# A graph network on eight cores: fewer warm-up products, and half of the adjacency split for three rounded products in layers 1 and 2

**Profile.** How to read it: one execution, slowest core, us unless ns; L and a number is a source line. 1 busy time by engine, 2 the same in 40 slices (tenths; PEclk the granted TensorE clock), 3 DMA queues, 4 the chain that set the end, 5 groups by cost and what they waited for, 6 DMA issues and landing times.

```text
span 172.6 us, 2314 instructions; the slowest of 8 cores (171.8 to 172.6 us)
## 1 busy us (share of the span) xinstructions
PE 162.1 (94%) x738; PEld 106.9 (62%) x738; DVE 107.3 (62%) x284; ACT 76.1 (44%) x143; POOL 61.7 (36%) x87
## 2 busy tenths in 40 slices
PE   6999999997999999999999899999999999999922
PEld 6985677896445554456557644864587558565811
DVE  3821459899988978778816663484257426632793
ACT  3550448996272131405036721753176137513640
POOL 1720143341372035702733551209336403740220
PEclk9999999999999999999999999999999999999995
DMA  5998899920000160000000000000000000000011
GB/s 169 221 302 251 266 295 306 345 121 4 0 0 0 45 198 4 0 4 0 0 0 0 0 4 0 0 0 0 0 0 4 0 0 2 2 4 0 0 61 61
DMA packets 5056, 11.50 MB, mean 67 GB/s; under 512 B 562, under 2 KB 1074, under 8 KB 5044
## 3 DMA queue, kind: packets, MB, share of 16 engines
q1 hardware_dynamic: 5040, 11.35, 21.4%
q10 hardware_dynamic: 4, 0.00, 0.0%
HBM read 10.83 MB, written 0.52 MB: 66 GB/s over the span
## 4 chain that ended last, share of the span: by engine, by line
PE 85%; issue 4%; DVE 3%; ACT 2%; POOL 2%; POOLq 1%; DVEq 0%; ACTq 0%
PE bank L454 20%; PE bank L579 20%; PE bank L409 7%; PE bank L405 6%; PE bank L406 6%; PE bank L413 6%; PE bank L419 5%; PE bank L436 3%; PE bank L559 1%; PE bank L498 1%; DVE gru_work L1018 1%; PE bank L502 1%; PE bank L499 1%; PE bank L477 1%; PE bank L474 1%
## 5 line engine op out<-in xcount | busy, mean ns | idle before, releaser
L1122 POOL TENSOR_TENSOR gru_work<-gru_work,h 128x512 f32<-128x512 f32 x10 | 12.9, 1286 | 37.3 <-ACT gru_work L784 37.3
L1088 POOL TENSOR_TENSOR rstd<-vareps,neghalf 128x2 f32<-128x2 f32 x20 | 14.5, 732 | 30.3 <-DVE vareps L884 17.7
L454 PE MATMUL bank<-adj_raw,cb 128*128 128x512 f32 x48 | 21.5, 593 | 0.0
L579 PE MATMUL bank<-edges,gn_lo 128*128 128x512 fp8e4 x80 | 20.5, 379 | 0.3 <-DVE gn_lo L1033 0.3
L579 PE MATMUL bank<-edges,gn_hi 128*128 128x512 fp8e4 x80 | 20.6, 380 | 0.2
L993 DVE SCALAR_TENSOR_TENSOR s_lo<-bank,s_hi 128x512 fp32r<-128x512 f32 x10 | 6.9, 692 | 18.9 <-ACT s_hi L764 18.9
L454 PEld LDWEIGHTS bank<-adj_raw,cb 128*128 128x128 f32 x48 | 8.9, 190 | 9.4 <-issue 8.9
L454 PE MATMUL bank<-adj_raw,h 128*128 128x512 f32 x32 | 14.4, 592 | 0.0
L579 PEld LDWEIGHTS bank<-edges,gn_lo 128*128 128x128 f16 x80 | 7.7, 98 | 10.0 <-DVE gn_lo L1033 0.8
L764 ACT ACTIVATE s_hi<-bank 128x512 fp32r<-128x512 f32 x10 | 6.0, 598 | 17.8 <-PE bank L579 17.8
L405 PE MATMUL bank<-h_hi,w_hi 128*128 128x512 f32 x32 | 13.8, 432 | 0.0
(11 more groups left out here) (123 smaller groups left out, 339.8 us busy)
## 6 DMA issues: line engine op xcount, KB each, us to landing
adj_raw<-in_adjT SPq DMA_DIRECT2D x16, 256.0 KB, 8.6
rows<-in_adj SPq DMA_DIRECT2D x8, 512.0 KB, 10.1
gru_work<-in_weights SPq DMA_DIRECT2D x1, 704.0 KB, 14.8
gru_work<-in_weights SPq DMA_DIRECT2D x2, 256.0 KB, 8.9
x_and_cols<-in_x SPq DMA_DIRECT2D x1, 266.0 KB, 2.7
x_and_cols<-in_x SPq DMA_DIRECT2D x1, 256.0 KB, 3.2
rms_b<-in_lines SPq DMA_DIRECT2D x1, 256.0 KB, 9.8
out<-x_and_cols SPq DMA_DIRECT2D x1, 256.0 KB, 2.6
```

The source lines that it names most:

```text
L454: last = pe.matmul(GATHER[c][:, :], (cb, inner, cb)[layer][:, m, :], adj_raw[:, c, m, :], start=(m == 0), stop=(m == KT - 1))
L579: last = pe.matmul(P_S[c][:, :], piece[:, m, :], edges[:, m, half(c)], start=(a == 0 and m == 0 and piece is gn_hi), stop=(a == 1 and m == ...
L1088: pool.tensor_tensor(rstd[j][:, ts], vareps[j][:, ts], neghalf[:, ts], ALU.pow).then_inc(rstd_done[j], 1)
L1122: pool.tensor_tensor(z_t[:, c, :], z_t[:, c, :], h[:, half(c)], ALU.mult).then_inc(old_part_done, 1)
```

**Old kernel.**

| | before |
|---|---|
| median of the timed runs | 181.55 us (176.61 to 182.08) |
| time of the profiled execution | 174.38 us |
| its span | 172.6 us |
| TensorE busy | 162.1 us (94%) |
| VectorE busy | 107.3 us (62%) |
| ScalarE busy | 76.1 us (44%) |
| GpSimd busy | 61.7 us (36%) |
| share of TensorE in the chain that ended last | 85% |
| share of the gather's full matmuls (L454) in that chain | 20% |
| share of the warm-up products (L419) in that chain | 5% |

**Computes.**

```
h = relu(layernorm(x));  x = x + L0(h, adj)   # (eps*h + adj@h) @ W1 + b1, rmsnorm, silu, @ W2 + b2
h = relu(layernorm(x));  x = x + L1(h, adj)   # g = layernorm(h)*gamma + beta
                                              # h + relu((adj@g) @ W_rel + b_rel + g @ W_root)
h = relu(layernorm(x));  x = x + L2(h, adj)   # adj @ (h @ weight) + bias
h = relu(layernorm(x));  x = x + L3(h, adj)   # 5 steps: m = h @ weight[l];  agg = (adj != 0)^T @ m
                                              #          h = gru_cell(agg, h)
```

**Change tried.**

- 14 warm-up products instead of 24.
- New tiles `adjT_hi`, `adjT_lo` hold the rounded part and the remainder of the half c = 0 of the transposed adjacency. ScalarE writes the first (eight copies of 128 x 512), VectorE the second (eight subtractions), six of each while layer 0 runs and two at its end.
- In layers 1 and 2 the layer's input is split in the same way into `fn_hi` (ScalarE, 128 x 256 a part) and `fn_lo` (GpSimd). The gather of the half c = 0 is then three rounded products a tile; the half c = 1 stays a full 32-bit product.
- All lists of steps are in other orders. Among them: the load of the rms weights ("broadcast 0") stands behind `cols 1 1` and no longer behind `cols 1 7`; the bias products `b1 3` and `b1 5` and with them `mlp1 3` stand earlier on TensorE; VectorE converts its first two tiles of edges later.

```diff
 PE_ORDER = [
-    "warm 24, b1 0, b1 1, b1 2, gather 0 0 0, gather 0 0 1, gather 0 0 2, diag 0, gather 0 0 3",
-    "gather 0 1 0, mlp1 0, mlp1 1, mlp1 2, gather 0 1 1, gather 0 1 2, diag 1, gather 0 1 3, hidT 0",
-    "b1 3, mlp1 3, hidT 1, b1 4, mlp1 4, b1 5, mlp1 5, mlp2 0, hidT 2, hidT 3, mlpT 0, b1 6, mlp1 6",
+    "warm 14, b1 0, b1 1, b1 2, gather 0 0 0, gather 0 0 1, gather 0 0 2, diag 0, gather 0 0 3",
+    "gather 0 1 0, mlp1 0, mlp1 1, mlp1 2, gather 0 1 1, b1 3, mlp1 3, gather 0 1 2, diag 1",
+    "gather 0 1 3, hidT 0, hidT 1, b1 4, b1 5, mlp1 4, mlp1 5, mlp2 0, hidT 2, hidT 3, mlpT 0, b1 6",
...
@@ def gather(layer, c, q)
                 if layer and q == 0:
                     pe.wait_ge(ag_lo_done[layer - 1][c], 1)
+                if layer and c == 0:
+                    k = layer % 2
+                    pe.wait_ge(fn_hi_done[layer], q + 1)
+                    if layer == 1:
+                        pe.wait_ge(adj_hi_done, 2 * q + 2)
+                    for m in part_tiles(q):
+                        pe.matmul(GATHER[c][:, :], fn_hi[:, k, m, :], adjT_hi[:, m, :],
+                                  start=(m == 0), stop=False)
+                    pe.wait_ge(fn_lo_done[layer], q + 1)
+                    for m in part_tiles(q):
+                        pe.matmul(GATHER[c][:, :], fn_lo[:, k, m, :], adjT_hi[:, m, :],
+                                  start=False, stop=False)
+                    if layer == 1:
+                        pe.wait_ge(adj_lo_done, 2 * q + 2)
+                    for m in part_tiles(q):
+                        last = pe.matmul(GATHER[c][:, :], fn_hi[:, k, m, :], adjT_lo[:, m, :],
+                                         start=False, stop=(m == KT - 1))
+                else:
...
@@ ScalarE
+            def adj_hi(m):
+                act.wait_ge(adj_in[m], 16)
+                act.activation(adjT_hi[:, m, :], adj_raw[:, 0, m, :], ACT.Copy).then_inc(adj_hi_done, 1)
+
+            def input_hi(layer, p):
+                if layer == 1:
+                    act.wait_ge(normed[2], p + 1)
+                else:
+                    act.wait_ge(relu_done, p + 1)
+                src = (None, inner, cb)[layer]
+                act.activation(fn_hi[:, layer % 2, part(p), :], src[:, part(p), :], ACT.Copy
+                               ).then_inc(fn_hi_done[layer], 1)
@@ VectorE
+            def adj_lo(m):
+                dve.wait_ge(adj_hi_done, m + 1)
+                dve.tensor_tensor(adjT_lo[:, m, :], adj_raw[:, 0, m, :], adjT_hi[:, m, :].bitcast(F32),
+                                  ALU.subtract).then_inc(adj_lo_done, 1)
@@ GpSimd
+            def input_lo(layer, p):
+                pool.wait_ge(fn_hi_done[layer], p + 1)
+                pool.tensor_tensor(fn_lo[:, layer % 2, part(p), :], (None, inner, cb)[layer][:, part(p), :],
+                                   fn_hi[:, layer % 2, part(p), :].bitcast(F32), ALU.subtract
+                                   ).then_inc(fn_lo_done[layer], 1)
```

More of the change, by code:

```diff
@@ L135, in graph_layers @@
         adj_raw = sb("adj_raw", [P, NC, KT, CH], F32)
+        adjT_hi = sb("adjT_hi", [P, KT, CH], F32R)
+        adjT_lo = sb("adjT_lo", [P, KT, CH], F32R)
+        fn_hi = sb("fn_hi", [P, 2, KT, D], F32R)
+        fn_lo = sb("fn_lo", [P, 2, KT, D], F32R)
         edges = sb("edges", [P, KT, N], F8)
@@ L297, in graph_layers @@
         relu_done = sem("relu_done")
+        adj_hi_done = sem("adj_hi_done")
+        adj_lo_done = sem("adj_lo_done")
+        fn_hi_done = [None, sem("fn_hi_done1"), sem("fn_hi_done2")]
+        fn_lo_done = [None, sem("fn_lo_done1"), sem("fn_lo_done2")]
         ag_done = [[sem(f"ag_done{i}{c}") for c in range(NC)] for i in range(3)]
@@ L440, in gather @@
             def gather(layer, c, q):
[L441 to L444, removed]
                 if layer and q == 0:
                     pe.wait_ge(ag_lo_done[layer - 1][c], 1)
[L447 to L455, removed]
+                if layer and c == 0:
[16 more added lines that the diff above has]
+                else:
+                    if layer == 2:
+                        pe.wait_ge(relu_done, q + 1)
+                    elif layer == 1:
+                        pe.wait_ge(normed[2], q + 1)
+                    for m in part_tiles(q):
+                        if layer == 0:
+                            pe.wait_ge(normed[0], m + 1)
+                            pe.wait_ge(adj_in[c * KT + m], 16)
+                        if layer == 0 and m // TC == c:
+                            last = around_diagonal(c, m)
+                            continue
+                        last = pe.matmul(GATHER[c][:, :], (cb, inner, cb)[layer][:, m, :],
+                                         adj_raw[:, c, m, :], start=(m == 0), stop=(m == KT - 1))
@@ L821, in _ @@
             run(ACT_ORDER, {
-                "b1": load_b1, "table": table,                 "norm": norm_apply, "relu3": input_relu, "gather": agg_hi, "square": square,
+                "b1": load_b1, "table": table,                 "norm": norm_apply, "relu3": input_relu,
+                "input": input_hi, "adj": adj_hi, "gather": agg_hi, "square": square,
                 "silu": silu, "hidT": hidT_hi, "mlp2": mlp_bias, "yT": y_hi_piece, "relu": conv_relu,
@@ L1068, in _ @@
                 "var": norm_var, "veps": norm_eps, "scale": norm_scale, "edge": edge, "centre": norm_centre, "affine": norm_affine,
-                 "gather": agg_lo, "bias": bias_rest, "rms": rms_norm, "hidT": hidT_lo, "x1": x1, "yT": y_lo_piece,
+                 "gather": agg_lo, "adj": adj_lo, "bias": bias_rest, "rms": rms_norm, "hidT": hidT_lo, "x1": x1, "yT": y_lo_piece,
                 "skip": add_skip, "conv": conv_add, "h0n": h0_nodes_lo, "agg": arrived_lo, "rhn": r_times_hn,
@@ L1140, in split_state @@
                                    ALU.subtract).then_inc(h_lo_done, 1)
-            run(POOL_ORDER, {"ident": identity, "power": norm_power, "msq": mean_square, "rms": rms_power, "weights": weights_lo,
+            run(POOL_ORDER, {"ident": identity, "input": input_lo, "power": norm_power, "msq": mean_square, "rms": rms_power, "weights": weights_lo,
                              "bl2": add_b_l2, "zh": old_part, "split": split_state})
```

**Predicted.** TensorE, busy 94% of the span, was taken to bound the kernel; 2.3 + 2.6 - 1.8 gave about 3.1 us off 172.6 us, 1.8%, carried from the median of 181.55 us to 178.2 us, range 172.5 to 181.6.

**After the run.** Run time went down by 0.58%.

The kernel after took 173.47 us (median of 20 runs) against 174.51 us for the kernel before (also 20). The ratio is 0.9942 with a 95% interval of 0.9916 to 0.9968: faster by 0.6%, about 1.0 us, where a gain of 1.8% was forecast. The first median of 181.55 us came from the first three of the twenty runs, which took 176.61 to 182.08 us, while sixteen of the other seventeen took 173.9 to 175.07 us; this is why the forecast of 178.2 us also sits on another level than the measured times.

A forecast was written before the change was run, and what follows sets the result against it.

The forecast's parts named there:

- Ten warm-up products fewer: Warm-up on TensorE: twenty matmul records fewer free about 3.6 us, of which 2.3 us are kept, gap filling included.
- Earlier rms weights: Start of the kernel: with an earlier fourth product they help fill gaps after the shorter warm-up, within the 2.3 us.
- Three rounded products in place of a full one: Gathers of layers 1 and 2: 0.71 us a tile against 0.88 us, 2.6 us saved over sixteen tiles.
- 1.8 us were taken back for the added subtractions: Mostly layer 1: eight more subtractions each on VectorE and GpSimd, and input copies and subtractions, cost 1.8 us.
- The danger named: Layers 1 and 2: delayed normalisation makes TensorE wait at every part, losing both gains and 2 us more: 183.6 us.
- Layer 3 is the same work, later or earlier as a whole: Layer 3: its work only shifts as a whole; the sum gives it no gain or loss of its own.

**Why the prediction was right or wrong.**

The direction was right. The size was not: 1.8% forecast, 0.6% measured (ratio 0.9942, 0.9916 to 0.9968), and the sum was made of the wrong terms. That the measured 173.47 us lies between the forecast's bounds of 172.5 and 181.6 us says little, since these came from three runs at 176.61 to 182.08 us.

**The main cause of the measured outcome** is the new order of steps in layer 3. Put alone into the kernel before, it took 172.73 us against 174.29 us, ratio 0.991 (0.9884 to 0.9936): 1.6 us, more than the whole change. In layers 0 to 2 the cheaper products gain 2.6 us, and the new order of steps and the new place of a load take them back: the eight cores began layer 3 at 81.83 us on average before and at 81.53 us after, and the last of them at 82.07 and 82.24 us.

- **Ten warm-up products fewer were counted as 2.3 us: this term failed.** With 14 instead of 24 and nothing else the kernel took 174.4 us against 174.29 us, ratio 1.001 (0.9977 to 1.0043). The warm-up ends 3.0 us sooner, not 3.6 us, since its first records take longer than its last. TensorE then waits for adjacency tiles, and for the hidden layer, whose normalisation needs rms weights that land at 23.6 us. A chain of waits that shows only TensorE says that it was busy, not that its next inputs were there.
- **Earlier rms weights were to help to fill the gaps: as made, this step cost time.** Their load is one row read 128 times. In its new place, amid the adjacency tiles, it holds up the queue: 74 to 156 GB/s from 15 to 17 us on seven cores, and the last adjacency tile waited for until 24.7 to 25.8 us, against 21.6 to 22.3 us before. With the same bytes read from 128 rows the kernel took 171.63 us against 174.29 us, ratio 0.9839 (0.9801 to 0.9877), 1.0% or 1.8 us better than the change as made. On the median of all cores it is 0.8 us; the rest goes with single cores at a lower granted clock, which the four runs with 128 rows did not have.
- **Three rounded products in place of a full one were to save 2.6 us: right in size.** With full products put back into the kernel after, it took 1.5% longer, 2.6 us. But they did not save it over the kernel before. Put alone into the kernel before, the split made it slower, ratio 1.0049 (1.0018 to 1.008), as the products that waited for GpSimd's low parts of the input came 2.9 us late in all.
- **1.8 us were taken back for the added subtractions, mostly in layer 1: near in size, wrong in cause.** What is given back is the order that makes room for the split, a term that the sum put at nothing: with full products in both, the new lists took 2.0 us more in layers 1 and 2 than the old ones (22.15 and 18.66 us against 20.64 and 18.14 us), with none of the new subtractions. 0.78 us of it is a wait for the relu of layer 1 that the old order filled with gathers. The danger named, that TensorE would wait for its input at every part, did not come: it waited neither for a low part of the input nor for VectorE's adjacency subtractions, of which two ran in layer 1.
- **"Layer 3 is the same work, later or earlier as a whole": this step failed, and it is the one that decided.** The work is the same, its order is not. In the last step the first half of the state now comes ahead of the second half's new part, TensorE's wait for it fell from 3.21 to 2.44 us, and the end behind the last rounded product became 0.7 us shorter on average; the first three of the five steps gained 1.05 us, the last two nothing.

The parts add up roughly, in us: layer 3 lists -1.6, split -2.6, rms load +1.8, new order in layers 1 and 2 +2.0, warm-up 0: -0.4, against -1.0 measured. Each part carries 0.5 to 0.8 us of uncertainty. On the median of all cores, which single late cores don't move, they add up better: lists -1.75 (172.1 to 170.35 us), split -2.8 (173.0 to 170.2 us), rms load +0.8 (169.4 to 170.2 us), warm-up -0.2 (172.1 to 171.9 us) and again +2.0 for the order make -1.95 us, and 172.1 to 170.2 us, -1.9 us, was measured.

**What to carry to other kernels.**

A diff that reorders lists has to be read step by step in every stage, the quiet last one too: other orders of the same steps in layer 3 were worth 1.6 us here, and ten products fewer at the start nothing that the time shows. Before work at the head of a queue is cut, look up when the next inputs land, since a busy engine hides waits that come due at once when it gets faster. A product that becomes cheaper by splitting its input gains only if the split parts are made ahead of it, and the order that makes room for them has its own price. Where the slowest core sets the time, the median of all cores tells what an edit is worth, and the distance to the slowest core shows how much single late cores add.

**What the runs showed of the hardware.**

- **One row read 128 times slows the loads around it.** The load of 256 KB from one row of 2 KB cost 0.8 us on the median core, and 1.8 us on the slowest, against the same bytes from 128 rows. From 15 to 17 us seven cores moved 74 to 156 GB/s with the one row and all eight 205 to 293 GB/s with 128 rows; on core 6 the share of the DMA engines fell to 0.48 while tiles were waiting in the queue. The eighth core moved 321 GB/s with the one row too, so the slowing is not certain on every core. What in the memory or the queue is behind it was not tried.
- **A change of the kind of product costs TensorE nothing that the trace shows.** Full records start every 0.43 us and rounded ones every 0.23 us. The first rounded product behind a full one is stamped 0.03 us behind it and the next one 0.64 us later, together the 0.66 us that one record of each kind takes.
- **A single core can run at a lower granted clock than its neighbours.** In eleven of twenty runs of the kernel after the slowest core had 0.973 to 0.983, and the others of the same run mostly 0.985 to 0.996.
- **VectorE slows beside GpSimd.** In the run with the split alone, two steps that read two tensors each took 1.41 us while GpSimd subtracted; the same steps took 0.60 us before.

```profile
54.55 1.00 POOL L1164 TENSOR_TENSOR w_lo<-gru_work,w_hi 128x384 fp32r<-128x384 f32 x1
...
54.56 1.41 DVE L1031 SCALAR_TENSOR_TENSOR x_and_cols<-ca,rstd,x_and_cols 128x128 f32<-128x128 f32 x2
```

The Trainium skill says in GPSIMD Engine Reference, section 1 (Specifications), that GpSimd shares its interfaces to the on-chip memory with VectorE, with contention for VectorE instructions that have two inputs there. By that rule the trace agrees: the same step, with two such inputs, more than doubled.
